# A language-model block with a selective scan and experts: expert tiles of two sizes, and a rearranged beginning of the scan

## What was changed

The expert stage takes 32 tiles of 256 rows and 8 of 128; every fifth tile is a small one, the last too. The table gets entries for the small tiles. The loops of the stage are written out, tile by tile. In the scan stage the delta products of chunk 0 go to the three PSUM banks of y; GpSimd's first part of chunk 0's B comes seven gathers earlier; chunk 1's third projection, and chunk 0's skip product, come ahead of step 0; a few filling matmuls are added on TensorE; and the logarithm is written to a buffer of its own, so that it no longer waits for the transfer that reads its input.

```diff
-NT = 40
+PAIRS, SINGLES = 32, 8
+NT = PAIRS + SINGLES
...
+            sp_ln = sb("sp_ln", [P, MT, CH], F32, mctx)
...
-                    if g == GT - 6:
+                    if g == GT - 13:
                         take_first_part(0)
...
-                def dt_out(c, m):
-                    evacuate(c, f"DT{m}", delta[:, c % 2, m, :], bias=dt_b[:, m, :])
+                def first_z_of(m):
+                    act.wait_ge(first_filled, m + 1)
+                    nc.scalar.activation(delta[:, 0, m, :], y_ps[:, m, :], ACT.Identity, bias=dt_b[:, m, :])\
+                        .then_inc(first_z, 1)
...
                 def softplus_ln(c):
-                    act.wait_ge(corrected, 16 * c)
-                    nc.scalar.activation(sp_one[:, :, :], sp_one[:, :, :], ACT.Ln, scale=-1.0, bias=1.0)\
+                    act.wait_ge(minus_done, c)
+                    nc.scalar.activation(sp_ln[:, :, :], sp_one[:, :, :], ACT.Ln, scale=-1.0, bias=1.0)\
                         .then_inc(ln_done, 1)
...
                         if not begun:
-                            if n == 0:
-                                xin_out(1, 0)
-                                xin_out(1, 1)
-                            if n == 1:
-                                xin_out(1, 2)
-                            if n in (2, 3):
-                                conv_out(1, n - 2)
+                            if n < MT:
+                                xin_out(1, n)
+                            if n == 3:
+                                conv_out(1, 0)
+                                conv_out(1, 1)
...
                             if n == 12:
+                                softplus_ln(c + 1)
                                 gres_out(c + 1, 2)
-                            if n == 13:
-                                softplus_ln(c + 1)
...
-                        if n == 0:
+                        if n == 0 and begun:
                             skip(c)
...
-                        if not begun:
-                            if n == 0:
-                                project_in(1, "IN2", 2)
-                                convolve(1, 0)
-                            if n == 1:
-                                convolve(1, 1)
-                            if n == 2:
-                                convolve(1, 2)
+                        if not begun and n < MT:
+                            convolve(1, n)
...
                 project_x(0)
+                spin(1, ident[:, :])
+                pe.wait_ge(dt_ready, 1)
                 for m in range(MT):
-                    project_dt(0, m)
+                    nc.tensor.matmul(y_ps[:, m, :], w_dt_sb[:, m * P:(m + 1) * P], dt_sb[:, :], start=True, stop=True)\
+                        .then_inc(first_filled, 1)
                 project_in(0, "RES1", MT + 1)
                 project_in(0, "RES2", MT + 2)
+                spin(4, ident[:, :])
+                broadcast_b(0, 0)
                 for part in range(2):
                     turn(1, part)
-                broadcast_b(0, 0)
                 project_in(1, "IN0", 0)
                 broadcast_b(0, 1)
                 project_in(1, "IN1", 1)
+                skip(0)
                 broadcast_b(0, 2)
+                project_in(1, "IN2", 2)
...
+            EVERY = PAIRS // SINGLES + 1
+            entry = [PAIRS + j // EVERY if j % EVERY == EVERY - 1 else j - j // EVERY for j in range(NT)]
+            blocks = [1 if e >= PAIRS else TT for e in entry]
+            blocks_to = [sum(blocks[:j]) for j in range(NT + 1)]
+            def width(j):
+                return blocks[j] * P
...
-                                mm = nc.tensor.matmul(hp[:, bank, half, at:at + TS],
-                                                      w1_sb[side, i, c, f * P:(f + 1) * P], xp[side, i % 2, c, :],
+                                mm = nc.tensor.matmul(hp[:, bank, half, at:at + w],
+                                                      w1_sb[side, i, c, f * P:(f + 1) * P], xp[side, j % 2, c, 0:w],
                                                       start=(c == 0), stop=(c == DP - 1))
...
-                    for t in range(TT):
+                    for t in range(blocks[j]):
                         for f in range(FT):
...
-                with pe.Fori(0, NT // 4 - 1) as q:
-                    for i in range(4):
-                        at_tile(first_product, q, i + 1)
-                        at_tile(turn, q, i + 2)
-                        second_product(q, i)
...
+                for j in range(NT):
+                    if j + 1 < NT:
+                        first_product(j + 1)
+                    if j + 2 < NT:
+                        turn(j + 2)
+                    second_product(j)
```

More of the change, by code:

```diff
@@ L52 @@
 PAD_ROW = E * LIST
-NT = 40
-assert (2 * TOK + E * (TS - 1)) // TS < NT and NT % 4 == 0
+PAIRS, SINGLES = 32, 8
+NT = PAIRS + SINGLES
+assert (2 * TOK + E * (P - 1)) // P - 2 * PAIRS < SINGLES and TS == 2 * P
 HALO = TAPS - 1
@@ L66, in number_uses @@
     order = [(0, "TA"), (0, "TB")] + [(0, f"IN{m}") for m in range(MT)] + [(0, f"CONV{m}") for m in range(MT)]
-    order += [(0, u) for u in ("RES0", "XP", "DT0", "DT1", "DT2", "RES1", "RES2")]
+    order += [(0, u) for u in ("RES0", "XP", "RES1", "RES2")]
     order += [(1, u) for u in ("TA", "TB", "IN0", "IN1", "IN2", "CONV0", "CONV1")]
@@ L268, in mamba_moe @@
             tile_no = sb("tile_no", [P, NT], F32, mctx)
+            single_no = sb("single_no", [P, SINGLES], F32, mctx)
+            single_start = sb("single_start", [P, E], F32, mctx)
+            single_end = sb("single_end", [P, E], F32, mctx)
+            single_e = sb("single_e", [P, SINGLES], F32, mctx)
+            single_row = sb("single_row", [P, SINGLES], F32, mctx)
+            single_fit = sb("single_fit", [P, SINGLES, E], F32, mctx)
             count = sb("count", [P, E], F32, mctx)
@@ L1105, in softplus_end @@
                     dve.wait_ge(correction_added, 16 * c)
-                    nc.vector.tensor_tensor(delta[:, s, :, :], delta[:, s, :, :], sp_one[:, :, :], ALU.add)\
+                    nc.vector.tensor_tensor(delta[:, s, :, :], delta[:, s, :, :], sp_ln[:, :, :], ALU.add)\
                         .then_inc(delta_ready, 1)
@@ L1373, in _ @@
                     tile_no[:, 0:TOK // TS].unsqueeze(1).broadcast_to([P, E, TOK // TS]), ALU.is_gt))
+                step(nc.vector.tensor_reduce(single_end[:, :], fills[:, :, :], AX_X, ALU.add))
+                step(nc.vector.scalar_tensor_tensor(
+                    fills[:, :, :], tile_no[:, 0:TOK // TS].unsqueeze(1).broadcast_to([P, E, TOK // TS]), float(P),
+                    count[:, :].unsqueeze(2).broadcast_to([P, E, TOK // TS]), ALU.add, ALU.is_lt))
                 step(nc.vector.tensor_reduce(tiles_of[:, :], fills[:, :, :], AX_X, ALU.add))
+                step(nc.vector.tensor_tensor(single_e[:, :], single_end[:, :], tiles_of[:, :], ALU.subtract))
+                step(nc.vector.tensor_tensor_scan(single_end[:, :], ones[:, 0:E], single_e[:, :], 0.0,
+                                                  ALU.mult, ALU.add))
+                step(nc.vector.scalar_tensor_tensor(single_start[:, :], tiles_of[:, :], float(TS), list_start[:, :],
+                                                    ALU.mult, ALU.add))
                 step(nc.vector.tensor_tensor_scan(tile_end[:, :], ones[:, 0:E], tiles_of[:, :], 0.0, ALU.mult, ALU.add))
@@ L1394, in _ @@
                 step(nc.vector.tensor_tensor(row_f[:, :], row_f[:, :], idle[:, :], ALU.add))
+                step(nc.vector.tensor_tensor(
+                    single_fit[:, :, :], single_no[:, :].unsqueeze(2).broadcast_to([P, SINGLES, E]),
+                    single_end[:, :].unsqueeze(1).broadcast_to([P, SINGLES, E]), ALU.is_ge))
+                step(nc.vector.tensor_reduce(single_e[:, :], single_fit[:, :, :], AX_X, ALU.add))
+                step(nc.vector.tensor_tensor(single_fit[:, :, :],
+                                             single_e[:, :].unsqueeze(2).broadcast_to([P, SINGLES, E]),
+                                             expert_no[:, :].unsqueeze(1).broadcast_to([P, SINGLES, E]), ALU.is_equal))
+                step(nc.vector.tensor_tensor(single_fit[:, :, :], single_fit[:, :, :],
+                                             single_start[:, :].unsqueeze(1).broadcast_to([P, SINGLES, E]), ALU.mult))
+                step(nc.vector.tensor_reduce(single_row[:, :], single_fit[:, :, :], AX_X, ALU.add))
+                step(nc.vector.tensor_tensor(row_f[:, PAIRS:NT], row_f[:, PAIRS:NT], single_row[:, :], ALU.add))
+                step(nc.vector.tensor_tensor(te_f[:, PAIRS:NT], te_f[:, PAIRS:NT], single_e[:, :], ALU.min))
+                step(nc.vector.tensor_scalar(te_i[:, :], te_f[:, :], float(E - 1), None, ALU.min))
                 step(nc.vector.tensor_scalar(idle[:, :], te_f[:, :], float(E), float(PAD_ROW), ALU.is_ge, ALU.mult))
@@ L1440, in _, with load_rows, load_weights @@
             def _(sp):
```

(147 more changed lines are left out.)

74 lines of the change are left out of this document (31 added, 43 removed).

## The program it belongs to

```python
h = onehot(x) @ W                                     # the embedding
xin, res = split(layernorm(layernorm(h)) @ in_proj_w.T)       # with ln_w, ln_b
xin = silu(conv1d(xin, conv_w, 4 taps) + conv_b)
dt, Bm, Cm = split(xin @ x_proj_w.T)
delta = softplus(dt @ dt_proj_w.T + dt_proj_b)
# for every state n and step t:  h_n = exp(delta * A_n) * h_n + delta * Bm_n * xin ;  y += h_n * Cm_n
y = (scan(xin, delta, A, Bm, Cm) + xin * D_param) * silu(res)
h = h + y @ out_proj_w.T
z = layernorm(layernorm(h))                           # with gamma, beta
probs = softmax(z @ router_w); top 2 of 8, their weights normed to 1
h = layernorm(h) + h + sum over the two experts e of weight_e * (silu(z @ w1[e]) @ w2[e])
```

## Where the time went without the edit

| what | value |
|---|---|
| time, median of 3 | 1299.79 us (1297.52 to 1301.88) |
| the profiled execution, and its span | 1301.51 us, 1299.7 us |
| TensorE matmuls busy | 1170.3 us (90%) |
| VectorE busy | 842.5 us (65%) |
| ScalarE busy | 666.7 us (51%) |
| GpSimd busy | 712.9 us (55%) |
| mean granted TensorE clock | 0.924 |

### One profiled run, no edit

The page is one execution under the profiler, slowest core; times in us unless marked ns, Lnnn a source line. Parts: engine busy times, 40 slices in busy tenths (PEclk is TensorE's granted clock), DMA queues, the critical chain, the costliest instruction groups (busy, mean ns, idle before and its releaser), DMA issues.

```text
span 1299.7 us, 15398 instructions
## 1 busy us (share of the span) xinstructions
PE 1170.3 (90%) x4646; PEld 677.2 (52%) x4646; DVE 842.5 (65%) x1281; ACT 666.7 (51%) x1112; POOL 712.9 (55%) x353
## 2 busy tenths in 40 slices
PE   9888899899899899899989986788899999999995
PEld 3233244434334345335334343344498988888895
DVE  5477899899989989989999989992101111111110
ACT  3636647656755846846756754342144344344341
POOL 6644646657757667767666757764223333333333
PEclk9688889899979989979979978978999999999998
DMA  2101311221221141141132141119677787677770
GB/s 65 47 16 49 82 48 34 73 76 59 72 81 51 46 103 65 49 104 58 55 84 78 40 107 58 58 51 190 165 175 170 174 191 172 173 176 175 177 173 2
DMA packets 99953, 124.15 MB, mean 96 GB/s; under 512 B 11122, under 2 KB 88386, under 8 KB 99904
## 3 DMA queue, kind: packets, MB, share of 16 engines
q1 hardware_dynamic: 81760, 99.00, 27.1%
q0 software_dynamic: 18144, 24.59, 9.9%
HBM read 93.67 MB, written 22.77 MB: 90 GB/s over the span
## 4 chain that ended last, share of the span: by engine, by line
PE 43%; issue 31%; POOL 16%; DVE 3%; DMA 3%; ACT 2%; POOLq 0%; DVEq 0%; ACTq 0%
PE hp L1591 13%; PE yp L1607 12%; POOL hc L473 11%; PE y_ps L929 3%; PE b_bc L800 3%; POOL lists L456 3%; DMA du<-sp_one 3%; PE tr L1573 2%; PE work L837 2%; PE work L845 2%; PE work L836 2%; DVE hst L1228 2%; DVE dbu L1243 1%; POOL post_rstd L203 1%; PE work L883 1%
## 5 line engine op out<-in xcount | busy, mean ns | idle before, releaser
L473 POOL TENSOR_TENSOR hc<-hst,c_bc 128x1536 f32<-128x1536 f32 x128 | 442.7, 3459 | 269.0 <-DVE hst L1228 264.7
L929 PE MATMUL y_ps<-hc,ident 128*128 128x512 f32 x768 | 392.2, 651 | 6.0 <-POOL hc L473 6.0
L1510 POOL DMA_INDIRECT out<-ys,token x80 | 123.4, 1542 | 247.4 <-DVE ys L1658 203.5
L929 PEld LDWEIGHTS y_ps<-hc,ident 128*128 128x128 f32 x768 | 153.1, 207 | 198.9 <-issue 188.3
L1658 DVE TENSOR_SCALAR ys<-yp,gate_c 128x192 f32<-128x192 f32 x80 | 29.7, 413 | 314.6 <-PE yp L1607 314.6
L1243 DVE TENSOR_TENSOR dbu<-du,b_bc 128x1536 f32<-128x1536 f32 x128 | 221.3, 1729 | 10.0 <-PE b_bc L915 5.6
L682 ACT ACTIVATE decay_ps<-delta,a_neg 128x512 f32<-128x512 f32 x256 | 169.6, 683 | 98.3 <-DVE hst L1228 97.8
L1591 PE MATMUL hp<-xp,w_sb 64*128 64x256 f32 x1440 | 166.2, 382 | 4.4 <-ACT xp L1533 4.4
L1547 ACT ACTIVATE hid<-hp 128x512 f32<-128x512 f32 x120 | 67.3, 595 | 191.0 <-PE hp L1591 191.0
L1228 DVE TENSOR_TENSOR_SCAN hst<-decay_ps,dbu 128x512 f32<-128x512 f32 x128 | 148.3, 1199 | 24.6 <-ACT decay_ps L682 24.4
L1607 PE MATMUL yp<-w_sb,hid 128*128 128x192 f32 x960 | 162.6, 326 | 0.0
(11 more groups left out here) (171 smaller groups left out, 1159.6 us busy)
## 6 DMA issues: line engine op xcount, KB each, us to landing
c_bc<-c_scratch SPq DMA_DIRECT2D x64, 512.0 KB, 3.7
w_sb<-w SPq DMA_DIRECT2D x40, 576.0 KB, 5.4
w_sb<-w SPq DMA_DIRECT2D x40, 288.0 KB, 4.0
xt<-lists SPq DMA_DIRECT2D x40, 197.0 KB, 4.6
w_sb<-w SPq DMA_DIRECT2D x40, 192.0 KB, 3.9
du<-sp_one POOLq DMA_DIRECT2D x7, 768.0 KB, 8.3
delta<-du POOLq DMA_DIRECT2D x7, 768.0 KB, 5.8
lists<-pad SPq DMA_DIRECT2D x8, 591.0 KB, 10.9
```

What stands on the lines that cost most here:

```text
L473: nc.gpsimd.tensor_tensor(hc[:, n % HS, :, :], hst[:, n % 2, :, :], c_bc[:, (n // CG) % 2, n % CG:n % CG + 1, :].broadcast_to([P, MT, CH]) ...
L929: mm = nc.tensor.matmul(y_ps[:, m, :], ident[:, :], hc[:, n % HS, m, :], start=False, stop=(n == N - 1))
L1510: nc.gpsimd.indirect_dma_start(out, bass.IndirectOffsetOnAxis(token[:, i, t:t + 1], 0), ys[:, i, t, :], None, bounds_check=TOK - 1, oob_is ...
```

## Timing with the edit

Run time went down by 2.9%.

The changed kernel takes 1261.73 us (1260.11 to 1262.40), against 1299.43 us for the kernel before beside it: a ratio of 0.9707, with an interval of 0.9688 to 0.9726, 37.7 us less.

| stretch | before, us | after, us | difference |
|---|---|---|---|
| start to the first gating product (chunk 0, and two steps of chunk 1) | 185.46 | 176.03 | -9.4 |
| first to last gating product (chunks 1 to 7) | 699.02 | 687.83 | -11.2 |
| last gating product to the first expert product | 48.49 | 49.98 | +1.5 |
| first expert product to the end of the last | 353.64 | 332.01 | -21.6 |
| last expert product to the end | 13.09 | 13.65 | +0.6 |

A forecast was written before the change was run, and what follows sets the result against it. TensorE was taken to set the pace in the expert stage, and VectorE to be nearly always busy in the scan. Savings of 29 + 5 + 9 + 6 = 49 us bring 1299.8 to 1251 us, range 1234 to 1271.

The forecast's parts named there:

- small tiles: Expert stage: each of eight tiles of 128 rows saves 3.05 to 4.4 us of TensorE's work, 29 us taken in all.
- a shorter tail: End of the kernel: a small last tile with one scatter-add behind it instead of two gives 5 of 17 us.
- chunk 0: Scan stage: VectorE's 7.1 us wait for decays goes and the scan starts some 3 us earlier, together 9 us.
- the logarithm: Scan stage: its own buffer ends ScalarE's 41.7 us of waiting for the transfer, mostly hidden from VectorE; gives 6 us.
- the upper bound: Expert stage: a small tile's first product at best halves to 2.05 us, so the tile saves 4.4 us.
- The lower bound: Expert stage: weight loads of 3.4 us set a small first product's pace; it saves 0.7 us, the tile 3.05.
- The steps added to the table of tiles: Table of tiles: the twelve added steps are short and run beside the scatters.
- The strongest way to the other side: Expert stage: fetching straight code holds TensorE up 1.5 us in each of 40 tiles, 60 us, giving 1311; slower: chance 0.03.

## Review

### Why the prediction was right or wrong

The forecast was 1251 us, 1234 to 1271; measured were 1261.7, inside the range and 10.7 us above the likeliest case. It summed 29 us for small tiles, 5 for a shorter tail, 9 for chunk 0 and 6 for the logarithm, 49 in all; the kernel gave 37.7, and the two traces 40.2: 21.6 in the expert products, 9.4 in chunk 0, 11.2 in chunks 1 to 7, less 1.5 between scan and experts and 0.6 in the tail. That the range held is in part luck, for two terms gave less than forecast and one gave more.

**The main cause.** Two things of nearly equal size make the kernel faster. In the expert stage eight tiles of 256 rows became tiles of 128, and the stretch of expert products fell from 353.6 to 332.0 us; with the expert stage changed alone the kernel took 1278.2 us, against 1297.3 for the kernel before beside it. In the scan stage the last gating product (VectorE's product of y with the gate, which ends a chunk) starts 20.6 us earlier, 9.4 from chunk 0 and 11.2 from chunks 1 to 7. With the logarithm alone put back, chunks 1 to 7 took 699.1 us, as before (699.0), instead of 687.8; the kernel as a whole took 1264.5 us, 2.7 more than the changed one, so only part of that gain was left at the end.

**Each small tile saves 3.05 to 4.4 us of TensorE's work, and the time falls by as much: right for the matmuls, and wrong for the tile.** The matmuls took 1.88 us less in the first product, 0.33 in the turning and 1.95 in the second, 4.16 us a tile, near the upper bound. The lower bound took the weight loads' busy time of 3.4 us a tile for a floor; beside short matmuls the same 36 loads took 2.09 us. But a cycle of five tiles fell only from 43.95 to 41.26 us, 2.7 a small tile. The eight small tiles together gave 21.6 us in the expert products where the forecast had 29. The failed step is that the prediction carried the whole saving of TensorE's work into the time. It overlooked that the written-out loops turn round ScalarE's order: the moving of tile j+2's rows (ScalarE's copy of the turned rows out of PSUM) now stands ahead of tile j+1's SiLU. ScalarE then waits for the turning with a finished product before it. Behind a big tile's second product (4.07 us) this is hidden, behind a small one's (2.12) it is not, and TensorE waits 1.38 us, seven times. With ScalarE's old order alone put back the expert products took 8.4 us less, with a wait of 0.18, and the kernel 1249.4 us, 12.3 less; of that 2.3 us came from a scan that ended earlier with the same code. The Trainium skill, "PSUM — Partial Sum Buffer", section "Engine vs sequencer instructions", says that ScalarE's queue is strictly first in, first out; the trace agrees, with 163.9 us of ScalarE's waiting for turned rows where it was 7.1 before.

**A shorter tail behind the last product gives 5 us: wrong, it gave none (-0.6).** The chain of waits of the kernel before was read as if its last product, ending at 1282.7 us, were the kernel's last. It was the second product of the last tile but one; the last ended at 1286.6, so the tail was 13.1 us and not 17. And the last scatter-add waits for those of the tile ahead, which a small last tile follows more closely: it starts 5.6 us behind the last product.

**The steps added to the table of tiles cost nothing: right.** In the changed kernel the first rows still could not be loaded before the last scatters had landed: the last of these was issued at 902.1 us, the table was ready at 900.7, and the rows were asked for at 907.2. With the expert stage changed alone, table and all, the way from the scan to the first expert product took 48.51 us, as before (48.49).

**Chunk 0 gives 9 us, by a wait of VectorE's of 7.1 us taken away and a start some 3 us earlier (10.1, of which it took 9): right in sum, not in its terms.** The wait of 7.1 us is gone and the first step starts 5.3 us earlier (57.5 instead of 62.8). But 4.0 us come back as a wait for a row of B: its product now stands behind the skip product, which ran from 65.9 to 71.2 us and mostly at the lower of TensorE's two clock levels, 1.2 GHz (granted 0.50 from 64 to 68 us, 0.64 from 68 to 72). Chunk 0's end moved about between runs of the same code, 172.3 to 176.0 us, against 185.5 and 185.9 with the old beginning, so the gain was 9.4 to 13.6 us, and the agreement with 9 is partly chance. Which of the edits to chunk 0 gave how much was not tried.

**The logarithm's own buffer gives 6 us, since VectorE hardly sees ScalarE's wait for the transfer: mis-sized, and for a reason that the prediction did not have.** Chunks 1 to 7 gained 11.2 us between the two traces (6.1 to 11.2 over all pairs of traces of old and new scan). The wait does reach VectorE: ahead of the last gating product, VectorE waits 6.7 us for decays in chunks 1 to 7 with the logarithm put back and 2.2 in the changed kernel, and 14.6 us for TensorE's products against 7.6. The larger part goes through TensorE's clock. ScalarE's wait makes TensorE idle, in chunk 2 for 2.6 us, its granted clock falls to 0.5 to 0.6 for some 16 us, and the projections at half speed hold up ScalarE and VectorE. With the logarithm left waiting as before and only that idle time of TensorE filled with products by zero, chunks 4 to 6 took 99.05, 99.03 and 98.38 us instead of 100.63, 101.88 and 100.74, and chunks 1 to 7 won back 7.5 of the 11.3 us; chunks 1 and 2 gained nothing by it, and in chunk 2 the clock had fallen at an earlier gap. The Trainium skill, "TensorE: Matmul & The Clock Gate", section "HAM oscillation — how this bites in real kernels", tells of a kernel whose clock falls in each idle stretch, so that the next work begins at half speed; the trace agrees, with 2.04 us for two matmuls that took 1.02. Not all of the gain reached the end: at the passage to the expert stage the changed kernel loses 3.2 us, 1.5 ahead of the first expert product and 1.7 in it. The first expert product there takes 5.84 us instead of 4.16, at a granted clock of 0.53 and 0.62 in its first 4 us. The two traces with the separate buffer show it, and none of the four without; what ahead of it makes the clock fall was not tried. With the logarithm put back the whole profiled execution was 6.0 us longer, the very figure of the forecast, but by accident: 11.3 us lost, 3.2 saved at the passage and 2.1 in a chunk 0 of the same code.

**The strongest way to the other side, straight code that holds TensorE up, did not come**: a big tile's period is 8.79 us in both traces.

### What to carry to other kernels

When work is made shorter on the engine that sets the pace, look up in program order what the other engines do within its old length: what was hidden behind 4.07 us was not behind 2.12, and putting two lines of ScalarE's program back took 8.4 us from the expert products. A diff that rewrites a loop also rewrites its order on each engine; compare the two orders engine by engine before summing. A short idle gap of TensorE can cost more by the granted clock after it than by its own length: chunk 2, with 2.6 us idle and some 16 us at a granted clock of 0.5 to 0.6, took 3.5 us longer.

### What the runs showed of the hardware that was not expected

After 2.61 us of idle time TensorE's granted clock was 0.62 and then 0.52 in two stretches of 8 us of the scan, not far from the lower level of 1.2 GHz. And a first expert product that followed 2.12 or 2.13 us of idle time ran in 4.16 us in four traces and in 5.84 in two; which of them went with the scan ahead of it. The same scan code could also find either clock behind the same gap: after 1.85 us of idle time in chunk 6 it was 0.68 over 16 us in the kernel before and 0.89 with the expert stage changed alone. The first product shows in the timeline and the windows of the kernel after:

```profile
913.84 5.84 PE L1611 MATMUL hp<-xp,w_sb 64*128 64x256 f32 x36 [2.13 <-ACT xp L1555]
```

```profile
913.84:915.84 2.00, 2.00 (x10) 1.67 (x12) 0.00 (x0) 0.00 (x0) 0.00 (x0) 0.53 0.99 305
915.84:917.84 2.00, 2.00 (x15) 1.62 (x14) 0.00 (x0) 0.00 (x0) 0.00 (x0) 0.62 1.06 233
917.84:919.84 2.00, 2.00 (x20) 1.53 (x17) 0.00 (x0) 1.19 (x3) 0.00 (x0) 1.00 1.02 218
```

Ten, fifteen and twenty matmuls stand in equal stretches, at 0.53, 0.62 and 1.00: the count rises with the granted clock, though not in proportion. Weight loads of 64 rows kept pace with matmuls of 128 columns, 36 of them in 2.09 us, though 36 beside longer matmuls showed 3.75 us busy.
